# Transformer layer on one core: attention mixes copied out by ScalarE, layer norm applied tile by tile a group later

### What does this kernel compute?

```python
h = x @ W + pe                                   # x: (8, 1024, 29) -> h: (8, 1024, 128)
# attention: 16 heads of 32, causal, no scaling of the scores
xh = einsum('bsi,hoi->bhso', h, Wl) + bl
Q, K, V = xh @ Wq, xh @ Wk, xh @ Wv
A = softmax(where(causal, -inf, Q @ K.T))
h = layernorm(h + concat_heads(A @ V) @ Wo.T + bo)
# product-key feed-forward: 8 heads, top 8 of 64 x 64 experts, then the second layer norm
h = layernorm(h + ffn(h))
```

### What does the change do?

ScalarE copies a finished `mixed[c]` from PSUM to `catT` as it is (slot (5, 3) for c = 0, slot (0, 3) of the next group for c = 1), and VectorE later multiplies it there by the reciprocal of the total, in place. Both totals are taken in the next group, at (0, 0) and (1, 2). The output map fills two halves of four tiles, each in a turn of its own of the `wide` buffers, and VectorE reads each half when it is done. The statistics of the layer norm are taken one group later, the table function and the reciprocal after them, and ScalarE applies the norm in eight operations of one tile, one at slot (u, 3) of units 4 to 11; VectorE's subtraction and multiplication over all eight tiles are gone. The embedding goes in two halves too. The pieces of the second pair of heads go from long to short, the transpose of the maxima is two slots later, and in the first group of an image the pieces start at (2, 3), where they started at (4, 2).

```diff
-PIECES = [piece for p in range(PAIRS)
-          for piece in [(qt, (2 * p, 2 * p + 1)) for qt in (2, 3)] + [(qt, (0, 1, 2, 3)) for qt in (0, 1) if p]
-          + [(qt, (h,)) for qt in range(4, QT) for h in (2 * p, 2 * p + 1)]]
+PIECES = ([(qt, (0, 1)) for qt in (2, 3)] + [(qt, (h,)) for qt in range(4, QT) for h in (0, 1)]
+          + [(qt, (h,)) for qt in range(QT - 1, 3, -1) for h in (2, 3)] + [(qt, (2, 3)) for qt in (3, 2)]
+          + [(qt, (0, 1, 2, 3)) for qt in (1, 0)])
 FIRST_OF_PAIR = (0, 10)
 MIX_SLOT = 1
+TOTAL_AT = ((0, 0), (1, 2))
 VALUES_AT = ((0, 2), (0, 3))
 VALUES_COPIED = (1, 0)
-TOTAL1_AT = (1, 2)
 OUT_GROUP = 0
-OUT_AT = ((1, 3), (2, 0), (2, 2), (2, 3), (3, 0), (3, 2), (3, 3), (4, 0))
-DEVIATE_AT = (6, 3)
-SCALE_AT = (7, 0)
+OUT_AT = ((1, 0), (1, 2), (1, 3), (2, 0), (3, 0), (3, 2), (3, 3), (4, 0))
+OUT_HALF = QT // 2
+EVICTED_AT = ((5, 3), (0, 3))
+NORM_GROUP = 1
+STATS_AT = (1, 0)
+DEVIATE_AT = (3, 3)
+INVERT_AT = (4, 0)
+NORMED_FROM = 4
 EMBED_GROUP = GROUPS - 2
 EMBED_AT = ((1, 3), (2, 0))
-ROWS_AT = (10, 0)
+ROWS_AT = (10, 2)
 Q_AT = ((10, 2), (10, 3))
 Q_ROUNDED = (11, 0)
 K_AT = ((11, 0), (11, 2))
 K_ROUNDED = (11, 3)
-TOTAL0_AT = (11, 3)
 PIECE_SLOTS = [(2, 3)] + [(u, h) for u in range(3, 10) for h in (0, 2, 3)]
-PIECE_SLOTS_OUT = [(4, 2), (4, 3)] + [(u, h) for u in range(5, 10) for h in range(HG)]
+PIECE_SLOTS_OUT = ([(2, 3), (3, 1), (4, 2), (4, 3)] + [(u, h) for u in range(5, 9) for h in range(HG)]
+                   + [(9, 0), (9, 2)])
...
+                    pe.sem_inc(passed, 1)
...
         def out_map(b, g, tiles, last):
-            buf, k = loop_use(b, g, "out", last)
             image = image_of(b, g)
-            if 0 in tiles:
-                wait_empty(pe, buf, k)
-                pe.wait_ge(x_here_loaded, 16 * (image + 1))
             for t in tiles:
-                if P * t % CHUNK == 0:
-                    pe.wait_ge(mixed_free[P * t // CHUNK], 1 + GROUPS * (image + 1))
-                cols = slice(P * t, P * (t + 1))
+                half, at = t // OUT_HALF, t % OUT_HALF
+                buf, k = loop_use(b, g, f"out{half}", last)
+                if at == 0:
+                    wait_empty(pe, buf, k)
+                    pe.wait_ge(x_here_loaded, 16 * (image + 1))
+                    pe.wait_ge(normalised, 2 * GROUPS * (image + 1) - 1 + half)
+                cols, dst = slice(P * t, P * (t + 1)), wide[buf][:, P * at:P * (at + 1)]
                 for gm in range(GROUPS):
-                    nc.tensor.matmul(wide[buf][:, cols], catT[:, gm, cols], woT[:, gm, :], start=(gm == 0), stop=False)
-                mm = nc.tensor.matmul(wide[buf][:, cols], x_here[:, cols], wtok[:], start=False, stop=True)
-            if QT - 1 in tiles:
-                mm.then_inc(wide_full[buf], 1)
-        embed(None, 0, range(2), False)
+                    nc.tensor.matmul(dst, catT[:, gm, cols], woT[:, gm, :], start=(gm == 0), stop=False)
+                mm = nc.tensor.matmul(dst, x_here[:, cols], wtok[:], start=False, stop=True)
+                if at == OUT_HALF - 1:
+                    mm.then_inc(wide_full[buf], 1)
...
+        def evict_mix(b, g, c, last):
+            act.wait_ge(mixes, RING + 12 * (GROUPS * b + g) + (4, 12)[c])
+            if c == 0 and g == OUT_GROUP and not is_first(b):
+                buf, k = loop_use(b, -1, "out1", last)
+                act.wait_ge(wide_full[buf], k + 1)
+            nc.scalar.copy(catT[:, g % GROUPS, CHUNK * c:CHUNK * (c + 1)], mixed[c][:]).then_inc(mixed_free[c], 1)
+        def deviate(image):
+            act.wait_ge(moments_ready, 2 * QT * (image + 1))
             nc.scalar.activation(rstd[:], moments[:, :, 1], ACT.Sqrt, bias=eps[:, 0:1]).then_inc(deviation, 1)
+        def norm_tile(image, t):
+            if t == 0:
+                act.wait_ge(nrm_ready, image + 1)
+            dst = h1[:, QT * image + t, :] if isinstance(image, int) else \
+                h1[:, bass.ds(image * QT + t, 1), :].rearrange("p o d -> p (o d)")
+            nc.scalar.activation(dst, y[:, t, :], ACT.Identity, bias=shift[:, t:t + 1], scale=rstd[:, t:t + 1])\
+              .then_inc(normed, 1)
...
+                        if (u, h) == EVICTED_AT[0]:
+                            evict_mix(b, g, 0, last)
+                        if (u, h) == EVICTED_AT[1] and not (is_first(b) and g == 0):
+                            evict_mix(b, g - 1, 1, last)
+                        if (u, h) == DEVIATE_AT and g == NORM_GROUP and not is_first(b):
+                            deviate(b - 1)
+                        if h == HG - 1 and u >= NORMED_FROM and g == NORM_GROUP and not is_first(b):
+                            norm_tile(b - 1, u - NORMED_FROM)
                         if (u, h) == Q_ROUNDED and two:
                             round_operand(b, g, 0, last)
                         if (u, h) == K_ROUNDED and two:
                             round_operand(b, g, 1, last)
             if last:
-                deviate(b, GROUPS - 1)
+                evict_mix(b, GROUPS - 1, 1, last)
+                deviate(b)
+                for t in range(QT):
+                    norm_tile(b, t)
+                act.wait_ge(normed, QT * B)
...
-                pool.wait_ge(mixed_free[c], n + 1)
+                if not (is_first(b) and g == 0):
+                    pool.wait_ge(normalised, 2 * n + c - 1)
...
         def normalise(b, g, c, last):
             n = GROUPS * b + g
             buf, k = loop_use(b, g, f"total{c}", last)
+            if not (isinstance(n, int) and n == 0 and c == 0):
+                dve.wait_ge(normalised, 2 * n + c)
             dve.wait_ge(wide_full[buf], k + 1)
-            dve.wait_ge(mixed_free[1 - c], n + 1 + c)
             nc.vector.reciprocal(recip[:], wide[buf][:, 0:CHUNK]).then_inc(wide_free[buf], 1)
             wait_read(dve, buf, k)
-            nc.vector.tensor_tensor(catT[:, g % GROUPS, CHUNK * c:CHUNK * (c + 1)], mixed[c][:], recip[:], ALU.mult)\
-              .then_inc(mixed_free[c], 1)
-        def centre(b, g, last):
-            buf, k = loop_use(b, g, "out", last)
+            dve.wait_ge(mixed_free[c], n + 2)
+            here = catT[:, g % GROUPS, CHUNK * c:CHUNK * (c + 1)]
+            nc.vector.tensor_tensor(here, here, recip[:], ALU.mult).then_inc(normalised, 1)
+        def read_output(b, g, half, last):
+            buf, k = loop_use(b, g, f"out{half}", last)
             image = image_of(b, g)
+            if not (isinstance(image, int) and image == 0):
+                dve.wait_ge(normed, QT * image)
             dve.wait_ge(wide_full[buf], k + 1)
-            nc.vector.tensor_tensor(y[:].rearrange("p t d -> p (t d)"), wide[buf][:],
-                                    peb[:].rearrange("p t d -> p (t d)"), ALU.add).then_inc(wide_free[buf], 1)
-            wait_read(dve, buf, k)
+            tiles = slice(OUT_HALF * half, OUT_HALF * (half + 1))
+            nc.vector.tensor_tensor(y[:, tiles, :].rearrange("p t d -> p (t d)"), wide[buf][:, 0:CHUNK],
+                                    peb[:, tiles, :].rearrange("p t d -> p (t d)"), ALU.add).then_inc(outputs_read, 1)
+            dve.wait_ge(outputs_read, 2 * image + half + 1)
+            dve.sem_inc(wide_free[buf], 1)
+        def moments_of(image):
             for t in range(QT):
                 nc.vector.bn_stats(stats[:, t, :], y[:, t, :]).then_inc(moments_ready, 1)
             dve.wait_ge(moments_ready, 2 * QT * image + QT)
             dve.sem_inc(passed, 1)
             for t in range(QT):
                 nc.vector.bn_aggr(moments[:, t, :], stats[:, t, :]).then_inc(moments_ready, 1)
-            dve.wait_ge(moments_ready, 2 * QT * (image + 1))
-            nc.vector.tensor_tensor(y[:], y[:], moments[:, :, 0:1].broadcast_to([P, QT, D]), ALU.subtract)\
-              .then_inc(centred, 1)
-        def scale(b, g):
-            image = image_of(b, g)
+        def invert(image):
             dve.wait_ge(deviation, image + 1)
             nc.vector.reciprocal(rstd[:], rstd[:]).then_inc(rstd_ready, 1)
-            dve.wait_ge(centred, image + 1)
             dve.wait_ge(rstd_ready, image + 1)
-            dst = h1[:, QT * image:QT * (image + 1), :] if isinstance(image, int) else h1[:, bass.ds(image * QT, QT), :]
-            nc.vector.tensor_tensor(dst, y[:], rstd[:, :, None].broadcast_to([P, QT, D]), ALU.mult).then_inc(normed, 1)
-            dve.wait_ge(normed, image + 1)
...
+                        for half in range(2):
+                            if at == OUT_AT[OUT_HALF * half + OUT_HALF - 1] and g == OUT_GROUP and not is_first(b):
+                                read_output(b, -1, half, last)
+                            if at == EMBED_AT[half] and g == EMBED_GROUP and two:
+                                add_positions(b, g, half, last)
+                        if at == STATS_AT and g == NORM_GROUP and not is_first(b):
+                            moments_of(b - 1)
+                        if at == INVERT_AT and g == NORM_GROUP and not is_first(b):
```

(93 more changed lines are left out.)

7 lines of the change are left out of this document (3 added, 4 removed).

### What does the profiler show before the change?

The page is one execution under the profiler, slowest core; times in us unless marked ns, Lnnn a source line. Parts: engine busy times, 40 slices in busy tenths (PEclk is TensorE's granted clock), DMA queues, the critical chain, the costliest instruction groups (busy, mean ns, idle before and its releaser), DMA issues.

```text
span 3646.1 us, 79186 instructions
## 1 busy us (share of the span) xinstructions
PE 3044.6 (84%) x28105; PEld 2059.7 (56%) x28168; DVE 2887.6 (79%) x7872; ACT 1452.8 (40%) x2690; POOL 1336.3 (37%) x868
## 2 busy tenths in 40 slices
PE   6888888888888888888568888888888888888888
PEld 4334343433434343332467777777777777777777
DVE  4676766567665757664399999999999999999998
ACT  0554545455454545545123332333323333233332
POOL 0675756667576656757111111111111111111110
PEclk8999999999999999998689999999999999999999
DMA  2111101111110111100100000000000000000000
GB/s 57 37 37 36 38 20 39 37 26 35 34 37 19 38 36 36 37 21 20 57 3 2 2 2 3 2 2 2 3 2 2 2 2 3 2 2 2 2 3 4
DMA packets 60357, 67.84 MB, mean 19 GB/s; under 512 B 23089, under 2 KB 33230, under 8 KB 59998
## 3 DMA queue, kind: packets, MB, share of 16 engines
q1 hardware_dynamic: 60190, 65.56, 7.2%
HBM read 10.45 MB, written 4.19 MB: 4 GB/s over the span
## 4 chain that ended last, share of the span: by engine, by line
DVE 35%; issue 12%; PE 3%; DVEq 1%; DMA 0%; ACT 0%; SPq 0%; ACTq 0%
DVE ranks L1208 6%; DVE row_hot L1302 4%; DVE sided L1295 4%; DVE vals L1310 4%; DVE tops L1203 4%; DVE place L1221 2%; DVE block_hot L1283 2%; PE weight_ps L1020 2%; DVE match L1226 1%; DVE best L1216 1%; DVE coded L1237 1%; DVE expert L1258 1%; DVE cand L1211 1%; DVE choice L1250 0%; PE up_ps L1032 0%
## 5 line engine op out<-in xcount | busy, mean ns | idle before, releaser
L585 ACT ACTIVATE probs<-score 128x512 f32<-128x512 f32 (+3 forms) x1536 | 741.0, 491 | 795.4 <-PE score L437 558.6
L693 DVE TENSOR_REDUCE maxima<-wide 128x1 f32<-128x640 f32 (+5 forms) x704 | 686.0, 1025 | 176.2 <-PE wide L410 175.3
L624 POOL TENSOR_TENSOR sums<-sums,probs 128x2048 f32<-128x2048 f32 (+3 forms) x256 | 780.5, 3049 | 104.7 <-ACT probs L585 85.1
L1020 PE MATMUL weight_ps<-sided,row_hot 128*128 128x64 f16 x8192 | 353.9, 203 | 283.5 <-DVE row_hot L1302 148.9
L1134 POOL CAST ranksf<-ranks 128x128 f32<-128x128 uint32 x64 | 23.8, 372 | 1507.8 <-DVE ranks L1208 1507.8
L1090 ACT ACTIVATE vals<-inner_ps 128x512 f32<-128x512 f32 x512 | 306.1, 598 | 663.7 <-PE inner_ps L1007 663.7
L434 PE MATMUL score<-stack 98*128 98x512 f16 (+3 forms) x1536 | 508.8, 340 | 36.0 <-ACT probs L585 17.2
L1020 PEld LDWEIGHTS weight_ps<-sided,row_hot 128*128 128x128 f16 x8192 | 308.6, 104 | 365.5 <-DVE vals L1310 156.1
L408 PE MATMUL wide<-stack 96*128 96x512 f16 (+3 forms) x1536 | 405.7, 341 | 111.0 <-DVE maxima L693 86.3
L1007 PE MATMUL inner_ps<-xT,down 128*128 128x128 f32 x4096 | 479.5, 278 | 2.2 <-ACT vals L1090 2.2
L1007 PEld LDWEIGHTS inner_ps<-xT,down 128*128 128x128 f32 x4096 | 474.1, 191 | 2.8 <-ACT vals L1090 2.4
(11 more groups left out here) (119 smaller groups left out, 3778.5 us busy)
## 6 DMA issues: line engine op xcount, KB each, us to landing
stack<-parts SPq DMA_DIRECT2D x768, 64.0 KB, 2.0
out_dram<-result SPq DMA_DIRECT2D x64, 64.0 KB, 1.5
down<-in_downT_dram SPq DMA_DIRECT2D x1, 2048.0 KB, 10.7
stack<-neg_parts SPq DMA_DIRECT2D x64, 8.0 KB, 1.8
x_next<-in_xT_dram SPq DMA_DIRECT2D x8, 116.0 KB
x_here<-in_xT_dram SPq DMA_DIRECT2D x8, 116.0 KB
peT<-in_peT_dram SPq DMA_DIRECT2D x1, 512.0 KB, 4.4
peb<-in_pe_dram SPq DMA_DIRECT2D x1, 512.0 KB, 5.5
```

The costliest lines, as they stand in the source:

```text
L585: nc.scalar.activation(probs[u % RING][:, h, 0:w], score[h % 2][:, 0:w], ACT.Exp)\
L624: nc.gpsimd.tensor_tensor(dst, dst, src, ALU.add).then_inc(pool_sums, 1)
L693: nc.vector.tensor_reduce(maxima[:, heads[0]:heads[0] + n, qt], src, AX_X, ALU.max)\
L1020: mm = nc.tensor.matmul(weight_ps[:, k % 2, 2 * BLOCKS * s:2 * BLOCKS * (s + 1)], row_hot[:, t // NEAR, :, t % NEAR], sided[:, FAR * part ...
```

### How long did it take before?

| what | before |
|---|---|
| time, median of 3 runs | 3657.86 us (3649.91 to 3663.01) |
| profiled execution, its own time | 3647.88 us |
| profiled execution, span of the trace | 3646.1 us |
| TensorE matmul busy, whole span | 3044.6 us (84%) |
| VectorE busy, whole span | 2887.6 us (79%) |
| ScalarE busy, whole span | 1452.8 us (40%) |
| GpSimd busy, whole span | 1336.3 us (37%) |
| mean granted TensorE clock | 0.939 |
| `probs` exponentials (L585), 1536 | 741.0 us busy, 491 ns each |
| row maxima (L693), 704 | 686.0 us busy, 1025 ns each |
| reciprocals of totals (L714), 64 | 214.6 us busy, 3353 ns each |
| last normalised mix (L716) starts | 1744.9 us |

### What was predicted before the run?

TensorE was taken to set the attention's pace, with gaps. Plain groups 40 us plus first groups 28, minus 6 for the end and 5 for returning waits, gave 57 us less: 3600 us, range 3560 to 3648.

### Faster or slower?

The edit cost 2.0% of the run time.

The changed kernel takes 3729.66 us (median of 4 runs, 3728.52 to 3733.62) against 3654.24 us before (median of 4 runs, 3649.91 to 3663.01). The ratio is 1.0205 (95% interval 1.0183 to 1.0228): it is slower, by 75 us. The profiled execution took 3728.52 us, its span is 3726.7 us.

A forecast was written before the change was run, and what follows sets the result against it.

The forecast's parts named there:

- The gain can only come from TensorE's gaps in the attention: In the attention, TensorE sets the pace with gaps and no other engine is near full, so only its gaps can give.
- Plain groups: Attention groups other than an image's first: net about 1.3 us less each, 31 groups, 40 us less.
- both waits: TensorE's waits in plain groups for the normalised mix, 0.9 us each, and the maxima's transpose, 1.6 us each, should go.
- ScalarE's copies: Two more 128x512 copies per plain group, some 0.6 us each; one hides, the other counts half to all.
- The statistics fit into VectorE's idle time one group on: Layer-norm statistics, moved one group later in the attention, fit into VectorE's idle time there; no size given.
- First groups: First group of an image: VectorE loses work, TensorE idles 6.8 instead of 10.5 us; 4 us in 7 images, 28 us.
- the low clock gone: In an image's first group, TensorE's low clock of 0.93 should go along with the fall in its idle time.
- The end: After the attention's last unit: one more total, reciprocal and multiplication and eight small operations, some 6 us more.
- The rival: ScalarE's copies and norm tiles disturb the score-exponential exchange in the attention, other gains return as waits: about 3690 us; slower 0.07.

### Why was the prediction wrong?

The prediction said 3600 us, 57 us less than before. The kernel took 3729.66 us, 75 us more. The main cause lies outside the stage that it looked at: **the feed-forward, whose code is the same, takes 131 us longer because the change puts 31 more VectorE instructions ahead of its hardware loop.** With 16 idle instructions more on VectorE ahead of that loop, and nothing else changed, the kernel took 3601.03 us; the kernel before with 31 of them, and no part of the change, took 3782.79 us; with 47 of them it took 3647.66 us, as without. In the slow place VectorE stands idle twice behind each of the 29 branches back, for 2.5 and 1.7 us, 121.8 us in all, and 151 packets more (1.24 MB) go over an instruction queue. The other 9 us of the 131 are not taken apart; TensorE's granted clock in the stage fell from 0.93 to 0.91.

Step by step:

- *The gain can only come from TensorE's gaps in the attention, and the sum has only terms of the attention.* This is the step that failed. The sum took the feed-forward as a constant since its code does not change. A hardware loop has a place as well as a code, and the place moved. The profile before could not have shown a price for it, as VectorE had no such idle time at the head of the loop; but the diff adds VectorE instructions ahead of a loop, and that was not thought of as a term or as a rival.
- *Plain groups, all but the first groups of images 1 to 7: both waits go, ScalarE's copies cost a little, 1.3 us less each.* Both waits went (1.2 us for the normalised mix and 1.6 us for the last maxima in a group at the middle of the run). The copies took 0.58 us each, and TensorE's wait for exponentials stayed, 201.0 us against 197.8 us in the same length of time. But the groups became 1.3 us longer, 48.0 against 46.7 us, 31 us in all with the sign the other way. One missing term is the multiplication of the mix by the inverse total: it read one operand from PSUM and now reads both from SBUF, and beside GpSimd's addition it takes up to 3.1 us instead of 0.7 us. In a fourth group of an image TensorE waits 2.4 us for what comes after it. With the inverse kept in PSUM the multiplication took 0.69 us each time, the fourth groups 43.2 us instead of 47.6 us, and the kernel 50.1 us less than with the 16 idle instructions alone. A row for this stood in the profile before: the norm's multiplication of 128x1024 from two SBUF operands took 3.1 to 3.4 us in seven images, each time beside an addition of GpSimd, and 1.2 us in the last one, with GpSimd idle. The subtraction of the same size, also from SBUF alone and with GpSimd idle, took 1.2 us. The prediction used 3.2 us as a price and did not ask why it was so high.
- *The arithmetic of that term.* The prediction counted half to all of one copy of 0.6 us against 2.5 us of waits, which gives 1.9 to 2.2 us a group; its 1.3 us comes out only if both copies are counted in full.
- *The statistics fit into VectorE's idle time one group on.* This step failed as well. The second groups of images 1 to 7, which took over the statistics, the table function and the norm, went from 45.8 to 48.9 us each, 21.4 of the 31 us, with the granted clock at 0.90 against 1.00 in one such group of either kernel. The second group of the first image, without that work, became 1.0 us shorter. With the inverse in PSUM these groups still took 48.3 us on average, so the slow multiplication alone does not explain them; what in the moved work costs the time was not tested.
- *First groups: 4 us less each, the low clock gone.* The direction was right and the size too small: 72.4 us less in seven groups, 10.3 us each, but against it stand the 21.4 us of the second groups, which now carry the norm's work. In one first group TensorE's idle time fell from 12.6 to 4.9 us where 3.7 us less were expected, and its busy time by 1.9 us, but the clock stayed low, 0.94 against 0.93. Starting the pieces earlier is not the reason: with the old slots the group still took 59.3 us and the kernel 3601.97 us. That VectorE's lost work is the reason fits this and was not shown.
- *The end: 6 us more.* What lies after the last operation that splits the turned row maxima took 73.1 us where it took 80.8 us, in part because that operation itself lies two slots later. The added operations are there, but the last output map, eight tiles, took 12.9 us where it took 21.9 us: before, it ran throughout at a granted clock of 0.50, and after, the clock was back at 1.00 behind the first tile. TensorE had stood idle for 6.2 us shortly ahead of it before and for 10.0 us after, so why the clock came back only then is open.
- *The rival: ScalarE's copies and norm tiles disturb the exchange of scores and exponentials, 3690 us.* The time did end on that side, for another reason; the wait it named did not grow.

The attention alone came out at 50.6 us less, close to the 57 us of the sum. That is no proof of its terms: the plain groups became 31 us longer where they were to become shorter, and the first groups and the end made up for it. That part of the agreement is luck.

### What carries over to other kernels?

When a change adds or removes instructions on an engine, look at every hardware loop that stands behind them on that engine, also in stages with the same code: compare the stage's length and the idle time "issue" at the head of the loop in the two traces. If gaps stand there, put a few idle instructions ahead of the loop and see; here 16 of them were worth 129 us, more than all the rest of the change. And when an operand moves from PSUM to SBUF on VectorE, look at what GpSimd does at that moment: an operation with one operand in PSUM may keep its time where the same one with two in SBUF does not.

### What did the runs show of the hardware?

**A taken branch back can cost 4.2 us, by the place of the loop.** A VectorE loop of 279 instructions ran without a gap at its head with 799 instructions ahead of it, with 846 (both kernels padded to that), with 845 and with 873, and with two gaps behind each branch back, 2.5 and 1.7 us, with 830. In the slow place sixteen equal instructions were cut after the third, or, in the kernel before with padding, after the second. The Trainium skill (Runtime: NRT & Kernel Launch, section Instruction fetch mechanics) says that most engines other than TensorE hold two blocks of 16 KiB, 256 instructions each, and that a taken branch to a target outside them has to wait for a fetch. The runs agree in this: the queue moved 1.24 MB more for 29 branches back, 43 KB each, an estimate of 2.6 of that page's blocks, and a loop of 279 instructions can lie in two or in three of them. In the changed kernel 6 instructions of the loop stand between the two gaps, register and semaphore instructions counted. With a boundary behind them and blocks of that page's 256, an estimate, the loop lies in three blocks from place 830 and in two from 799, 845, 846 and 873, as the gaps have it. The size of the blocks was not measured here.

**VectorE with two SBUF operands waits for GpSimd's additions.** The 128x512 multiplication took 3.11 us when it began 0.88 us after a GpSimd addition of 3.43 us, and 0.69 us at the same place with one operand in PSUM. Beside GpSimd's one-operand scaling of 128x512, in the first groups of images 1 to 7, it took 0.69 us six times and 0.89 us once, even with both in SBUF. The Trainium skill (SBUF — State Buffer, section Who interferes with whom) says that an operation of two tensors with both in SBUF contends with GpSimd's reads, and that the one that issues first decides who is held up. The trace agrees for the additions of GpSimd; beside its one-operand operation the delay was 0.2 us once and none six times.

**A wait of 2.4 us of TensorE is followed by a lower clock.** In the kernel after, around the wait that ended at 853.81 us (start and end, length; busy us and instructions of TensorE, its weight loads, VectorE, ScalarE and GpSimd; granted clock, DMA share, GB/s):

```profile
849.00:853.50 4.50, 2.01 (x21) 0.81 (x18) 4.47 (x3) 1.15 (x5) 4.42 (x2) 1.00 0.44 107
853.50:858.50 5.00, 4.55 (x23) 1.91 (x24) 3.89 (x5) 1.47 (x3) 2.84 (x2) 0.54 0.12 30
858.50:863.50 5.00, 5.00 (x26) 1.96 (x25) 3.15 (x4) 2.98 (x5) 0.00 (x0) 0.78 0.00 0
```

The granted clock, full while TensorE worked 2.01 of 4.5 us, is 0.54 in the 5 us that follow, which is mostly the level of 1.2 GHz, and then rises. In the plain group around it TensorE is busy for 42.66 us at a mean of 0.93; with the inverse in PSUM, where the multiplication is short and this wait is gone, the group at the same place of an image has 39.95 us at the full clock and is 4.3 us shorter. So the wait of 2.4 us went with about as much again in slower matmuls, 2.7 us.
